# One core, embedding to mixture of experts: text and image rows written straight into resident SBUF rows, the heads' output kept on chip, the output projection on 17 full tiles

## The edit

Rows change their places: partition 4b+a of tile t now holds row 4t+a of sequence b, so image rows fill tiles 0 to 8 and text rows tiles 9 to 16. The patch product gets one more matmul that adds the position and the bias (`where`, 37 x 128, times 37 rows), ScalarE copies the sum from PSUM into `h`, and the text gather writes into `h`; the store to DRAM and the load back go. The first norm takes the text tiles first. Its transposed columns are written tile by tile, and the copies on GpSimd pick out a pair's columns. The heads' output of all rows stays in SBUF as two float16 halves in one arena that the embedding's buffers and later the routing's lists also use. The output projection leaves the attention loop and stands at the head of `route`, on 17 tiles of 128 rows, in turn with the second norm. The final store goes back to sequence order in pieces of 768 bytes, issued from two engines.

```diff
@@ front: embedding
-            for first, last, rows, ready, count in ((0, S_IMG, emb, s_emb, IMG_TILES),
-                                                    (S_IMG, S, words, s_wm, 1)):
-                sp.wait_ge(ready, count)
-                for a in range(SG):
-                    sp.dma_start(img_rows[:, first + a:last:SG, :], rows[B * a:B * a + B, :, :]).then_inc(s_h0out, 16)
-            sp.wait_ge(s_h0out, 16 * 2 * SG)
-            for k, (t0, t1) in enumerate(LN_TILES):
-                sp.dma_start(h0[:, t0:t1, :], h0_d.rearrange("(p t) d -> p t d", t=NT)[:, t0:t1, :]).then_inc(s_h0in[k], 16)
-                pool.indirect_dma_start(words[:, t, :], None, io["L0_txt_weight"][:, :],
+                pool.indirect_dma_start(h[:, IMG_TILES + t, :], None, io["L0_txt_weight"][:, :],
-                if t >= 2:
-                    pe.wait_ge(s_emb, t - 1)
+                if t >= len(pbank):                                  # six PSUM banks
+                    pe.wait_ge(s_emb, t - len(pbank) + 1)
...
+                nc.tensor.matmul(out, where[:, P * t:P * t + P], pos[:, :], start=False, stop=True).then_inc(s_pe, 1)
+                    nc.scalar.copy(h[:, t, :], pbank[t % len(pbank)][:, 0:D]).then_inc(s_emb, 1)
+        LN_ORDER = ((IMG_TILES, IMG_TILES + 4), (IMG_TILES + 4, NT), (0, 4), (4, IMG_TILES))
@@ front: columns
-                out = xnT[:, :, 0:N].rearrange("q c (p t) -> q t c p", t=NT)[:, t0:t0 + cnt]
-                src = tbank[g % 2][:, 0:3 * P * cnt].rearrange("q (t c p) -> q t c p", c=3, p=P)
-                nc.scalar.copy(out, src).then_inc(s_tev, 1)
+                    nc.scalar.copy(xnT[:, :, P * t0:P * t0 + P * cnt],
+                                   tbank[g % 2][:, 0:3 * P * cnt].rearrange("q (c p) -> q c p", c=3)).then_inc(s_tev, 1)
-                nc.gpsimd.tensor_copy(dst[:, :, :], xnT[:, :, bass.ds(k * S2, S2)]).then_inc(done, 1)
+                by_row = xnT[:, :, bass.ds(k * 2 * SG, N)].rearrange("p c (t r) -> p c r t", r=P)[:, :, 0:2 * SG, :]
+                nc.gpsimd.tensor_copy(dst[:, :, :].rearrange("p c (r t) -> p c r t", t=NT), by_row).then_inc(done, 1)
@@ front: attention
                 for b in range(2):
-                    if not first:
-                        output(k - 1, b)
                     mix(k, b)
-                    nc.scalar.copy(hTh[:, b], bank[4][:, 0:HEADS_COLS]).then_inc(s_hh, 1)
+                    nc.scalar.copy(hTh[:, :, bass.ds(k * S2 + b * S, S)],
+                                   bank[4 + b][:, 0:HEADS_COLS].rearrange("q (h k) -> q h k", k=S)).then_inc(s_hh, 1)
@@ route: head
-                sp.dma_start(at[:, t0:t1, :], d["attn"].rearrange("(p t) d -> p t d", t=NT)[:, t0:t1, :]).then_inc(s_att[k], 16)
+            def project(t):
+                if t >= 4:
+                    pe.wait_ge(s_h, t - 3 + [t - 4 < t1 for _, t1 in LN_TILES].index(True) + 1)
+                for c in range(HP):
+                    for n, (x, w) in enumerate(((hTh, woh), (hTh, wol), (hTl, woh))):
+                        rows = x[:, c, :].rearrange("p (r t) -> p t r", t=NT)[:, t, :]
+                        mm = nc.tensor.matmul(bank[4 + t % 4][:, 0:D], rows, w[:, c, :],
+                                              start=(c == 0 and n == 0), stop=(c == HP - 1 and n == 2))
+                mm.then_inc(s_pj, 1)
+            for t in range(8):
+                project(t)
             for g, (t0, n) in enumerate(TG):
...
+                for t in range(8 + 4 * g, min(12 + 4 * g, NT) if g < 1 else NT if g == 1 else 0):
+                    project(t)
-                nc.vector.tensor_tensor(h[:, t0:t1], h[:, t0:t1], at[:, t0:t1], ALU.add).then_inc(s_h, 1)
+                nc.vector.tensor_tensor(h[:, t0:t1], h[:, t0:t1], bo[:, :].unsqueeze(1).broadcast_to([P, t1 - t0, D]),
+                                        ALU.add).then_inc(s_h, 1)
+                for t in range(t0, t1):
+                    dve.wait_ge(s_pj, t + 1)
+                    nc.vector.scalar_tensor_tensor(out=h[:, t, :], in0=bank[4 + t % 4][:, 0:D], scalar=1 / WSCALE,
+                                                   in1=h[:, t, :], op0=ALU.mult, op1=ALU.add).then_inc(s_h, 1)
@@ experts: end
-                sp.dma_start(by_tile[2][:, t0:t1, :], ysum[0][:, t0:t1, :]).then_inc(s_out, 16)
+                for a in range(0, SG, 2):                            # ScalarE issues a = 1, 3
+                    sp.dma_start(in_order[a, :, t0:t1, :], by_seq[a][:, t0:t1, :]).then_inc(s_out, 16)
```

More of the change, by code:

```diff
@@ L41 @@
 SG = P // B
+ARENA = 2 * IMG_TILES * KF * P + 2 * NT * D + 2 * NT * D
 def build(nc, io):
@@ L64, in build @@
         tables = n_tile, tile0, spans
-        front(nc, io, ident, ident16, h, d)
+        wo_halves = [sb(f"wo_{half}", [P, HP, D], F16) for half in "hl"]
+        bo = sb("bo", [P, D])
+        arena = sb("arena", [P, ARENA], F16)
+        front(nc, io, ident, ident16, h, wo_halves, bo, arena)
         raw = [sb("raw1", [P, M]),
@@ L71, in build, with front @@
         early = raw, s_raw
-        route(nc, io, ident, h, d, slots, tables, early)
+        route(nc, io, ident, h, wo_halves, bo, arena, d, slots, tables, early)
         experts(nc, io, ident16, d, slots, tables, early)
-def front(nc, io, ident, ident16, h0, d):
-    h0_d, attn_d = d["h0"], d["attn"]
+def front(nc, io, ident, ident16, h, wo_halves, bo, arena):
+    woh, wol = wo_halves
+    hTh, hTl = heads_by_token(arena)
     ctx = ExitStack()
@@ L88, in front @@
         tbank = [bank[2 + i][:, :].bitcast(F16) for i in range(2)]
-        xp = sb("xp", [P, KF, S_IMG * B])
+        pbank = [bank[i] for i in (0, 1, 4, 5, 6, 7)]
+        XP, XN = 2 * IMG_TILES * KF * P, 2 * NT * D
+        xp = arena[:, 0:XP].bitcast(F32).rearrange("p (t k c) -> p t k c", k=KF, c=P)
+        xn = arena[:, XP:XP + XN].bitcast(F32).rearrange("p (t d) -> p t d", d=D)
+        x16 = arena[:, XP + XN:ARENA].rearrange("p (t d) -> p t d", d=2 * D)
         pw = sb("pw", [P, KF, D])
-        pos = sb("pos", [P, IMG_TILES, D])
-        pbias = sb("pbias", [P, D])
-        emb = sb("emb", [P, IMG_TILES, D])
+        where = sb("where", [S_IMG + 1, IMG_TILES * P])
+        pos = sb("pos", [S_IMG + 1, D])
         ids = sb("ids", [P, TXT_TILES], I32)
@@ L138, in front @@
         s_emb = sem("patch_rows")
-        s_h0out, s_h0in = sem("h0_stored"), [sem(f"h0_loaded{k}") for k in range(len(LN_TILES))]
         s_chain = sem("dve_step")
@@ L155, in front @@
         block = ctx.enter_context(nc.Block())
-        TG = [(t0, min(2, NT - t0)) for t0 in range(0, NT, 2)]
-        LN_GROUPS = [[g for g, (t, _) in enumerate(TG) if t0 <= t < t1] for t0, t1 in LN_TILES]
-        img_rows = h0_d.rearrange("(b s) d -> b s d", s=S)
+        LN_ORDER = ((IMG_TILES, IMG_TILES + 4), (IMG_TILES + 4, NT), (0, 4), (4, IMG_TILES))
+        TG = [(t, min(2, t1 - t)) for t0, t1 in LN_ORDER for t in range(t0, t1, 2)]
+        LN_GROUPS = [[g for g, (t, _) in enumerate(TG) if t0 <= t < t1] for t0, t1 in LN_ORDER]
+        NORMED = [sum(n for _, n in TG[0:g + 1]) for g in range(len(TG))]
         HEADS_COLS = HP * S
+        QK_COLS, V_COLS = slice(0, 2 * INNER), slice(2 * INNER, 3 * INNER)
         @block.sync
@@ L182, in _ @@
-            sp.wait_ge(s_h0out, 16 * 2 * SG)
-            for k, (t0, t1) in enumerate(LN_TILES):
-                sp.dma_start(h0[:, t0:t1, :], h0_d.rearrange("(p t) d -> p t d", t=NT)[:, t0:t1, :]).then_inc(s_h0in[k], 16)
+                sp.dma_start(xp[:, t], io["xpT"][t]).then_inc(s_patch[t], 16)
+                if t == 0:
+                    sp.dma_start(where[:, :], io["where"][:, :]).then_inc(s_pos, 16)
+                    sp.dma_start(pos[0:S_IMG, :], io["L0_tok_pos_emb"][:, :]).then_inc(s_pos, 16)
+                    sp.dma_start(pos[S_IMG:S_IMG + 1, :], io["L0_tok_proj_b"].unsqueeze(0)).then_inc(s_pos, 16)
@@ L185, in _ @@
+            sp.dma_start(ident16[:, :], io["ident16"][:, :]).then_inc(s_id16, 16)
+            for k, cols in enumerate((QK_COLS, V_COLS)):
+                sp.dma_start(wqkv[:, cols], io["wqkv"][0:P, cols]).then_inc(s_w[k], 16)
+                for half in range(2):
+                    sp.dma_start(wqkvr[DR * half:DR * half + DR, cols], io["wqkv"][P:D, cols]).then_inc(s_w[k], 16)
+            sp.dma_start(ident[:, :], io["ident"][:, :]).then_inc(s_id, 16)
             sp.dma_start(wo[:, :, :], io["L0_attn_w_o"].rearrange("(c p) d -> p c d", p=P)).then_inc(s_wo, 16)
@@ L186, in _ @@
             sp.dma_start(bo[:, :], io["L0_attn_b_o"].partition_broadcast(P)).then_inc(s_wo, 16)
[L187 to L192, removed]
+            sp.wait_ge(s_wo, 32)
         @block.gpsimd
@@ L293, in mix, with attend @@
                 pe.wait_ge(s_ptev, 2 * k + b + 1)
-                pe.wait_ge(s_hev, 2 * k + b + 1)
+                if not isinstance(k, int) or k > 0:
+                    pe.wait_ge(s_hev, 2 * k + b - 1)
                 for hp in range(HP):
                     for odd in range(2):
-                        h = 2 * hp + odd
```

(142 more changed lines are left out.)

96 lines of the change are left out of this document (34 added, 62 removed).

## The computation

```python
# x [32,3,96,96], x_txt [32,32] -> h [32, 68, 192]: 36 image tokens and 32 text tokens a sequence
h = einsum('bnf,ef->bne', patches16x16(x), proj_w) + proj_b + pos_emb      # [32,36,192], f = 768
h = concatenate([h, txt_weight[x_txt]], axis=1)                            # 2176 rows in all
q, k, v = heads(ln(h) @ w_q), heads(ln(h) @ w_k), heads(ln(h) @ w_v)       # 12 heads of 64
o = softmax(q @ k.T / 8) @ v                                               # per sequence and head
h = h + o.reshape(32, 68, 768) @ w_o + b_o
z = ln(h)
# 4 groups of 8 experts: top 2 groups, top 4 experts in each; gates by softmax
h = h + sum_over_chosen(gate * (gelu(z @ W1[e] + b1[e]) @ W2[e] + b2[e]))  # 192 -> 768 -> 192
```

## The kernel as it stood

| what | before |
|---|---|
| time, median of 3 runs | 1114.39 us |
| the profiled execution: time, span | 1115.64 us, 1113.8 us |
| TensorE matmul busy | 913.8 us (82%) |
| TensorE weight loads busy | 853.8 us (77%) |
| VectorE busy | 710.3 us (64%) |
| ScalarE busy | 650.5 us (58%) |
| GpSimd busy | 471.7 us (42%) |
| granted TensorE clock, mean | 0.881 |

### One profiled run, no edit

How to read it: one execution, slowest core, us unless ns; L and a number is a source line. 1 busy time by engine, 2 the same in 40 slices (tenths; PEclk the granted TensorE clock), 3 DMA queues, 4 the chain that set the end, 5 groups by cost and what they waited for, 6 DMA issues and landing times.

```text
span 1113.8 us, 36536 instructions
## 1 busy us (share of the span) xinstructions
PE 913.8 (82%) x12707; PEld 853.8 (77%) x12708; DVE 710.3 (64%) x1779; ACT 650.5 (58%) x1420; POOL 471.7 (42%) x370
## 2 busy tenths in 40 slices
PE   5316999999995819969999999999999997877870
PEld 5215888888885708869998999999999997776770
DVE  1534655566554589966767666666757767766761
ACT  0295555555553312067777777777778767777760
POOL 2000000110000000057776777877777786645653
PEclk8657999999998555579999999999999999988985
DMA  9700000000003311045656455553645646766666
GB/s 235 211 0 1 6 8 8 6 5 8 8 8 97 126 80 61 2 129 115 159 113 148 75 115 110 107 122 67 162 66 119 149 68 186 176 181 181 176 154 210
DMA packets 65756, 110.19 MB, mean 99 GB/s; under 512 B 9794, under 2 KB 44260, under 8 KB 65092
## 3 DMA queue, kind: packets, MB, share of 16 engines
q1 hardware_dynamic: 34820, 72.30, 20.4%
q0 software_dynamic: 30912, 37.57, 20.0%
HBM read 83.29 MB, written 26.54 MB: 99 GB/s over the span
## 4 chain that ended last, share of the span: by engine, by line
PE 39%; DVE 4%; issue 4%; ACT 3%; DMA 3%; DVEq 2%; ACTq 1%; SPq 1%; POOL 0%; POOLq 0%
PE hps L1095 19%; PE ops L1104 18%; ACT w2h L1138 2%; PE xps L1079 2%; DMA w1lb<-b1s_d 1%; DVE hidl L1200 1%; DVE w2l L1188 1%; DVE part L1208 1%; DMA ysum<-yb_d 1%; ACT hid L1148 1%; DVEq L982 1%; DVEq L987 0%; DMA xg<-xrow_d,get_at 0%; ACTq L987 0%; DVEq L1208 0%
## 5 line engine op out<-in xcount | busy, mean ns | idle before, releaser
L1095 PE MATMUL hps<-xT,w1h 128*128 128x128 f16 x1836 | 257.5, 222 | 34.8 <-DMA w1lb<-b1s_d 21.7
L1104 PE MATMUL ops<-w2h,hidh 128*128 128x192 f16 x924 | 230.5, 249 | 13.9 <-DVE part L1208 13.9
L1031 POOL DMA_INDIRECT xg<-xrow_d,get_at x162 | 167.6, 1035 | 175.4 <-DVE get_at L1228 123.5
L1147 ACT ACTIVATE hidh<-hps 128x384 f16<-128x384 f32 x306 | 150.6, 492 | 138.6 <-PE ops L1104 115.5
L1104 PE MATMUL ops<-w2l,hidh 128*128 128x192 f16 x924 | 229.8, 249 | 0.0
L1104 PE MATMUL ops<-w2h,hidl 128*128 128x192 f16 x924 | 229.8, 249 | 0.0
L1200 DVE TENSOR_TENSOR hidl<-hid,hidh 128x384 f16<-128x384 f32 x306 | 170.2, 556 | 79.6 <-ACT hid L1148 58.8
L1095 PE MATMUL hps<-xT,w1lb 66*128 66x128 f16 x918 | 205.9, 224 | 0.0
L1095 PE MATMUL hps<-xT,w1hr 128*128 128x128 f16 x918 | 203.9, 222 | 0.0
L1095 PE MATMUL hps<-xT,w1l 128*128 128x128 f16 x918 | 203.4, 222 | 0.0
L1095 PEld LDWEIGHTS hps<-xT,w1h 128*128 128x128 f16 x1836 | 151.7, 100 | 44.3 <-issue 26.0
(11 more groups left out here) (205 smaller groups left out, 2003.0 us busy)
## 6 DMA issues: line engine op xcount, KB each, us to landing
raw<-in_W SPq DMA_DIRECT2D x33, 576.0 KB
raw<-in_W SPq DMA_DIRECT2D x33, 384.0 KB
raw1r<-in_W SPq DMA_DIRECT2D x66, 192.0 KB
xp<-in_xpT SPq DMA_DIRECT2D x9, 384.0 KB, 8.1
xg<-xrow_d,get_at POOLq DMA_INDIRECT x162
xrow_d<-xrow SPq DMA_DIRECT2D x1, 2176.0 KB, 6.6
attn_d<-ao SPq DMA_DIRECT2D x32, 51.0 KB
ya_d<-h SPq DMA_DIRECT2D x1, 1632.0 KB, 5.3
```

Source lines behind the costliest of these rows:

```text
L1031: pool.indirect_dma_start(xg[:, XROW * r:XROW * r + XROW], None, d["xrow"][:, :], bass.IndirectOffsetOnAxis(ap=get_at[:, r:r + 1], axis=0) ...
L1095: mm = nc.tensor.matmul(o, w, x, start=(k == 0), stop=(k == len(terms) - 1))
L1104: mm = nc.tensor.matmul(ops[:, 0:D], a[i][:, col], w[par][:, wcol], start=(i == 0 and c == 0 and a is hidh and w is w2h), stop=(i == 1 and ...
L1147: nc.scalar.activation(hidh[i][:, :], hps[i][:, 0:HALF], ACT.Gelu, scale=1.0 / WSCALE)
```

## On the chip

Faster: a run takes 5.5% less time than it did.

The changed kernel takes 1053.04 us (median of 4 runs, 1048.57 to 1055.5) against 1114.37 us before: a ratio of 0.9448 (95% interval 0.9414 to 0.9483), 61 us less. The forecast was 1037 us.

The account below looks back on a forecast made before the run. It took a chain of DRAM trip and column copies to bound the first stage, and TensorE the attention. Sum: 1114.4 - 43 - 41 + 5 + 1.5 = 1037 us, range 1018 to 1060.

Parts of the forecast that it names:

- the four terms: Whole kernel: 43 us saved up to the first projection, 41 in the attention; 5 added before the logits, 1.5 at the end.
- Ahead of the attention: Up to the first projection: without the DRAM trip and with contiguous copies, it begins near 47 us, about 43 us saved.
- The attention: Attention loop: without 576 output matmuls a pair takes about 13.4 us instead of 16, held by the softmax chain; 41 us saved.
- The strongest way to a slower kernel: Attention: gaps bring the clock to 0.54, 122 us more, ending near 1220 us; chance of a slower kernel 0.03.
- The head of the routing: Attention's end to logits: 306 projection matmuls, 25 us, partly cover the second norm; logits about 5 us later.
- The end and the experts: After the routing: the final store in small pieces adds about 1.5 us; the experts stay as they were.

## Review

### Why the prediction was nearly right

The forecast was 1037 us, 77 us less than before; the kernel takes 1053, 61 us less. Of the 62.4 us between the two profiled spans 37.5 are gained in the attention and 26.8 ahead of it, and the head of the routing gives 4.5 back. The direction and the stages were right and three of the four terms were met within 4 us; the error is in one term, 16 us, and the rest nearly cancels.

*Ahead of the attention: forecast 43 us saved, measured 26.8.* This is the term that was mis-sized. That the trip through DRAM and the strided column copies set the end there was right. With the strided column copies put back alone, the first projection moved to 80.0 us, from 63.9 in the profile of the changed kernel and 60 in three other runs with the same first stage, and the kernel took 1071.4 us instead of 1053.0. The rest of the gain, by subtraction some 11 us, is what the trip and the reordering gave less what the wait told next took; no run took these apart. What the forecast had left out is a new wait: the positions and the bias now enter the patch product by one more matmul, which began only at 21.8 us, while TensorE stood 10.65 us for the loads that it reads, a 37-row table first among them; the two tiles of patches behind the wait were multiplied at the lower clock (4.2 us instead of 2.2), and the last patch product ended at 48.6 us. With the load of the table made into two, of 32 and 5 rows, the same matmul ran at 10.6 us, the first projection began at 49.6 us, near the 47 of the forecast, and the kernel took 1039.3 us. The prediction has no term for this load of 166.5 KB. The Trainium skill's page "DMA: Bandwidth & Descriptors", under "Why a DMA increments its semaphore by 16 and not by 1", would by its rule send 37 rows through one engine; the kernel with the split load agrees, though no row shows the engines one by one.

*The attention: forecast 41 us saved, measured 37.5.* The sum was good, 13.6 us a pair for 13.4, but its reason was incomplete, and that it came out was in part luck. It gave the whole gain to the output matmuls that leave the loop. With 17 of 18 of them left out of the kernel before, the attention fell only from 255.6 to 248.5 us and the kernel from 1113.8 to 1106.2. The other half of the change in this loop, two PSUM banks by turns for the products with v (a bank is the buffer that TensorE writes a product to), has no word in the prediction, whose sum would have been the same with one. With one bank put back alone the attention took 276.9 us instead of 218.1 and the kernel 1112.75 us: nothing was left of the gain. The output matmuls had filled TensorE's wait for that bank; without them the gap is 1.5 us in each pair, and the granted clock in the attention is 0.81 instead of 0.96. With the one bank and 18 matmuls in the gap that nothing reads the clock was 0.99 and the kernel took 1068.0 us, faster with more work. So the main cause of the attention's gain is both together: fewer matmuls, and a bank more that leaves no gap where they stood. The second bank with the output matmuls still in the loop was not run; TensorE was idle for only 9.0 of the 255.6 us there, so it had little to gain alone.

*The strongest way to a slower kernel*, as forecast, was that gaps in the attention bring the clock down. It did not come to pass in the changed kernel, because of the second bank; but the mechanism is real, and the kernel with one bank put back shows it: 59 us more in the attention, 38 of them longer matmuls and 21 idle time. The forecast took the whole stage at 0.54; the measured 0.81 cost less. The Trainium skill's page "TensorE: Matmul & The Clock Gate", in "Part 1: The HAM clock gate", says that "the default state is throttled, and activity releases the throttle". The kernel with the gap filled agrees: 0.99 instead of 0.81.

*The head of the routing: forecast 5 us longer, measured 4.5.* The forecast had the projection on full tiles partly covered, and it is more than half hidden. With 17 of 18 of its matmuls left out, the head was 8.5 us shorter (46.4 to 37.9), though they are 21.7 us of TensorE's time: without them TensorE waits 5.9 us more, mostly for the norm, and the transposes and logits take 7.3 us more, at a clock of 0.50 instead of 0.88.

*The end and the experts.* The smaller pieces of the final store were put at 1.5 us; the end grew by 0.6, which no run took apart. The experts, forecast to stay, took 600.0 us instead of 603.4; no run asked why.

### What to carry to other kernels

When work leaves a TensorE-bound loop, look at which wait it was filling: a wait that cost nothing becomes a gap, and the gap, with what it takes from the granted clock, can cost more than the work did (here 276.9 us of attention without the work and 255.6 with it). Give the buffer behind that wait a second copy in the same step, and read the granted clock stretch by stretch, not over the whole stage. And look at the shape of every new load, not only its bytes: cutting 37 rows into 32 and 5 was worth 13.7 us here.

### What had not been expected of the hardware

With a load of 37 rows of 4.6 KB issued at 2.1 us, a matmul that reads it was held up until 21.8 us (18.5 to 19.3 in four other runs); with the same load as 32 and 5 rows, at the same place in the queue, nothing was held up at 10.6 us. A gap of 1.5 us in a pair of 17 us went with a clock of 0.81 in the attention, and 1.7 us of matmuls in that gap that nothing reads with a clock of 0.99 and 44.7 us less. A ScalarE copy of 128x768 float16 from PSUM took about 0.75 us to a contiguous destination and 3.3 us to every 17th element.
